# The end of the attention output pipeline and the entry into the experts, reordered, in a one-core layer kernel

### What does this kernel compute?

```python
x = x + attn(layernorm(x))        # state-space heads; ends in (Y * silu(gate)) @ W_out.T
logits = xn @ gate_w.T            # xn = layernorm(x); 8 experts, the two highest are taken
for e in range(8):                # low-rank experts (rank 16) on one shared MLP of width 704
    h_e = silu(xn @ w_up.T + 2*(xn @ up_A[e].T @ up_B[e].T)) * (xn @ w_gate.T + 2*(xn @ gate_A[e].T @ gate_B[e].T))
    ch = c[:, None] * h_e         # c: the softmax weight of expert e for the token, or 0
    mixed = mixed + ch
    low = low + 2 * (ch @ down_A[e].T @ down_B[e].T)
out = x + mixed @ w_down.T + low
```

### What was edited?

In steps 8 and 9, PE keeps the order project_out, logits, turn, turn_logits. In step 9 (`LASTSTEP - 2`) DVE does `moments` and `normalise` of block 7 before `split_low` of block 6; ACT does block 7's high part before the copy `lgT` of block 6. `turn(7)` writes to `ps_g`, free since the last silu, in place of `ps_t`, and waits for `sg_done` in place of `lo_done`. The high part of `db` moves to step 7 on ACT, behind `wd`. POOL's low parts of `da` and `db` wait until all low parts of u are made (`ul_done` 32), and that of `wd` waits for the normalisation of block 6 (`xn_ready` 7). The 12 matmuls of `a_x(0, 0)` move from the head of the experts' stage into PE's step 9 (`experts_in`).

```diff
-        SPLITS = {3: ("bu", "bg"), 4: ("au", "ag", "wu"), 5: ("wg",), 7: ("da", "wd"), 8: ("db",)}
+        SPLITS = {3: ("bu", "bg"), 4: ("au", "ag", "wu"), 5: ("wg",), 7: ("da", "wd", "db")}
+        LOW_PARTS = {3: ("bu", "bg"), 4: ("au", "ag", "wu"), 5: ("wg",)}
...
+        def turned(m):
+            return ps_g if m == NBLK - 1 else ps_t
...
-                at_least(pe, lo_done, m)
+                if m == NBLK - 1:
+                    pe.wait_ge(sg_done, CT * NBLK)
+                else:
+                    at_least(pe, lo_done, m)
...
+            def experts_in():
+                pe.wait_ge(expert_w.lo_done, 5)
+                for b, name in enumerate(("au", "ag")):
+                    pe.wait_ge(x_done, 2 * (NBLK - 1) + b + 1)
+                    for kt in range(KT):
+                        last = three_passes(pe, ps_o[b][:], w[name + "_h"][:, kt, :], w[name + "_l"][:, kt, :],
+                                            x2h[0][:, kt, :], x2l[0][:, kt, :], kt == 0, kt == KT - 1)
+                    last.then_inc(keep["ax_done"], 1)
...
-                if s >= NBLK and live(s - 3):
-                    logits(s - 3)
+                if s == LASTSTEP - 2:
+                    experts_in()
                 if live(s - 1):
                     project_out(s - 1)
-                if s < NBLK and live(s - 3):
+                if live(s - 3):
                     logits(s - 3)
-                if s < NBLK and live(s - 2):
+                if live(s - 2):
                     turn(s - 2)
                 if live(s - 3):
                     turn_logits(s - 3)
-                if s >= NBLK and live(s - 2):
-                    turn(s - 2)
...
+                if live(s - 3) and s != LASTSTEP - 2:
+                    copy_turned(s - 3)
...
+                if s == LASTSTEP - 2:
+                    copy_turned(s - 3)
...
-                for label in SPLITS.get(s, ()):
+                for label in LOW_PARTS.get(s, ()):
                     expert_w.split_lo(pool, label)
+            pool.wait_ge(ul_done, CT * NBLK)
+            for label in ("da", "db"):
+                expert_w.split_lo(pool, label)
+            pool.wait_ge(xn_ready, NBLK - 1)
+            expert_w.split_lo(pool, "wd")
...
-                if live(s - 3):
+                if live(s - 3) and s != LASTSTEP - 2:
                     split_low(s - 3)
...
                     normalise(s - 2)
+                if s == LASTSTEP - 2:
+                    split_low(s - 3)
...
-            a_x(0, 0)
             walk(pe, step)
```

More of the change, by code:

```diff
@@ L1165, in stored, with stage_back @@
         return 16 * sum(len(self.groups(n)) + 2 for n in range(p + 1))
-def stage_back(nc, d, keep, expert_items, routing):
+def stage_back(nc, d, keep, w, expert_items, routing):
     with ExitStack() as ctx:
@@ L1331, in turn @@
                 pe.wait_ge(xn_ready, m + 1)
-                at_least(pe, lo_done, m)
+                if m == NBLK - 1:
+                    pe.wait_ge(sg_done, CT * NBLK)
+                else:
+                    at_least(pe, lo_done, m)
                 for kt in range(KT):
                     for q in range(TPB):
-                        last = pe.transpose(ps_t[kt][:, q * P:(q + 1) * P], xn[:, q, kt * P:(kt + 1) * P], ident)
+                        last = pe.transpose(turned(m)[kt][:, q * P:(q + 1) * P], xn[:, q, kt * P:(kt + 1) * P], ident)
                 last.then_inc(tr_done, 1)
@@ L1376, in _, with copy_turned @@
                     turn_logits(s - 3)
-                if s >= NBLK and live(s - 2):
-                    turn(s - 2)
         @block.scalar
         def _(act):
+            def copy_turned(m):
+                act.wait_ge(l_done, m + 1)
+                at_least(act, lt_done, m)
+                act.activation(lgT[:], ps_l[:], ACT.Copy).then_inc(lT_done, 1)
             for s in range(LASTSTEP):
@@ L1401, in _ @@
                     routing.soften(act, 0, top_at, hot_at)
-                if s < NBLK:
-                    for label in SPLITS.get(s, ()):
-                        expert_w.split_hi(act, label)
-                if live(s - 3):
-                    act.wait_ge(l_done, s - 2)
-                    at_least(act, lt_done, s - 3)
-                    act.activation(lgT[:], ps_l[:], ACT.Copy).then_inc(lT_done, 1)
+                for label in SPLITS.get(s, ()):
+                    expert_w.split_hi(act, label)
+                if live(s - 3) and s != LASTSTEP - 2:
+                    copy_turned(s - 3)
                 if live(s - 2) and live(s + 1):
@@ L1420, in _ @@
                     for kt in range(KT):
-                        last = act.activation(x2h[place(m)][:, kt, :], ps_t[kt][:], ACT.Copy)
+                        last = act.activation(x2h[place(m)][:, kt, :], turned(m)[kt][:], ACT.Copy)
                     last.then_inc(hi_done, 1)
-                if s >= NBLK:
-                    for label in SPLITS.get(s, ()):
-                        expert_w.split_hi(act, label)
+                if s == LASTSTEP - 2:
+                    copy_turned(s - 3)
         @block.gpsimd
@@ L1487, in split_low @@
                 for kt in range(KT):
-                    last = v.tensor_tensor(x2l[place(m)][:, kt, :], ps_t[kt][:], f32(x2h[place(m)][:, kt, :]), ALU.subtract)
+                    last = v.tensor_tensor(x2l[place(m)][:, kt, :], turned(m)[kt][:], f32(x2h[place(m)][:, kt, :]), ALU.subtract)
                 last.then_inc(lo_done, 1)
@@ L1610, in stage_experts @@
             [sc.sem(f"{n}{k}") for k in range(2)] for n in ("x2_in", "msk_in", "w_in", "x1_in", "out_done"))
-        ax_done, mdif_done, amf_done, amh_done, aml_done = (
-            sc.sem(n) for n in ("ax_done", "mdif_done", "amf_done", "amh_done", "aml_done"))
+        mdif_done, amf_done, amh_done, aml_done = (
+            sc.sem(n) for n in ("mdif_done", "amf_done", "amh_done", "aml_done"))
+        ax_done = keep["ax_done"]
         ug0_done, ug1_done, s0_done, s1_done, p0_done, p1_done = (
@@ L2012, in program @@
         routing = Routing(Scope(nc, whole, "rt"), keep["late"])
-        stage_back(nc, d, keep, items, routing)
+        keep["ax_done"] = sm.sem("ax_done")
+        stage_back(nc, d, keep, w, items, routing)
         stage_experts(nc, d, w, keep, routing)
```

### What did one profiled run look like?

How to read it: one execution, slowest core, us unless ns; L and a number is a source line. 1 busy time by engine, 2 the same in 40 slices (tenths; PEclk the granted TensorE clock), 3 DMA queues, 4 the chain that set the end, 5 groups by cost and what they waited for, 6 DMA issues and landing times. The chain is left out here.

```text
span 1902.9 us, 33773 instructions
## 1 busy us (share of the span) xinstructions
PE 1822.7 (96%) x11720; PEld 1608.8 (85%) x11720; DVE 1483.9 (78%) x2529; ACT 1147.5 (60%) x2041; POOL 1382.4 (73%) x1854
## 2 busy tenths in 40 slices
PE   5879999999999999999999999999897999999998
PEld 5867888888888888888888888888785788888887
DVE  7877887888788788788788788786596777777777
ACT  6966666666666666666666666665563433343433
POOL 4877888888888888888888888886452566665665
PEclk9989999999999999999999999999898999999999
DMA  5455343424335233434424343340665211111210
GB/s 164 173 163 142 75 100 87 91 70 108 78 76 113 63 91 93 85 78 99 88 66 99 84 85 79 75 91 13 216 203 205 94 45 55 56 58 53 67 45 23
DMA packets 127952, 178.37 MB, mean 94 GB/s; under 512 B 43792, under 2 KB 67632, under 8 KB 127792
## 3 DMA queue, kind: packets, MB, share of 16 engines
q1 hardware_dynamic: 127792, 176.32, 35.5%
HBM read 134.57 MB, written 41.71 MB: 93 GB/s over the span
## 5 line engine op out<-in xcount | busy, mean ns | idle before, releaser
L440 POOL TENSOR_SCALAR hd_dec<-hd_cum,hd_cumT 128x256 f32<-128x256 f32 (+1 forms) x1024 | 422.8, 432 | 185.7 <-DVE hd_ps_dt L970 183.0
L955 DVE TENSOR_TENSOR hd_bc<-m_bank,hd_bc 128x512 fp32r<-128x512 f32 x512 | 353.2, 691 | 201.2 <-ACT hd_bc L791 139.6
L75 PE MATMUL m_bank<-m_xh,hd_w_h 128*128 128x512 f32 x1024 | 403.3, 394 | 10.2 <-DVE hd_bc L955 10.2
L76 PE MATMUL m_bank<-m_xl,hd_w_h 128*128 128x512 f32 x1024 | 401.9, 392 | 0.0
L77 PE MATMUL m_bank<-m_xh,hd_w_l 128*128 128x512 f32 x1024 | 399.3, 390 | 0.0
L446 POOL TENSOR_TENSOR hd_dec<-hd_dec,hd_mask 128x512 f32<-128x512 f32 x256 | 331.1, 1293 | 21.3
L808 ACT ACTIVATE hd_m_h<-hd_ps_v 128x384 fp32r<-128x384 f32 x256 | 126.0, 492 | 339.6 <-DVE hd_ps_v L970 336.2
L555 PE MATMUL hd_ps_v<-hd_bc 128*128 128x128 f32 (+1 forms) x1536 | 284.0, 262 | 0.7 <-DVE hd_m_l L978 0.6
L555 PE MATMUL hd_ps_dt<-hd_bc 128*128 128x128 f32 (+1 forms) x1536 | 283.3, 262 | 0.0
L555 PEld LDWEIGHTS hd_ps_v<-hd_bc 128*128 128x128 f32 x1536 | 249.4, 190 | 12.0 <-issue 2.2
L572 PE MATMUL hd_ps_v<-hd_m_h,hd_vp 128*64 128x256 f32 (+1 forms) x1024 | 256.9, 251 | 0.0
(11 more groups left out here) (287 smaller groups left out, 4084.3 us busy)
## 6 DMA issues: line engine op xcount, KB each, us to landing
hd_cum<-cum_scratch SPq DMA_DIRECT2D x64, 1024.0 KB, 8.6
hd_w_raw<-w_bc SPq DMA_DIRECT2D x32, 256.0 KB, 7.9
vT_scratch<-hd_vs SPq DMA_DIRECT2D x16, 512.0 KB, 2.9
val_scratch<-hd_vtok SPq DMA_DIRECT2D x16, 512.0 KB, 2.7
hd_vst<-val_scratch SPq DMA_DIRECT2D x128, 64.0 KB, 8.1
hd_vT<-vT_scratch SPq DMA_DIRECT2D x64, 128.0 KB, 6.4
y_scratch<-hd_yst SPq DMA_DIRECT2D x128, 64.0 KB, 2.7
bk_yb<-y_scratch SPq DMA_DIRECT2D x16, 512.0 KB, 6.5
```

The source lines that it names most:

```text
L75: pe.matmul(out, wh, xh, start=start, stop=False, skip_group_check=skip)
L76: pe.matmul(out, wh, xl, start=False, stop=False, skip_group_check=skip)
L440: last = pool.tensor_scalar(dec[t % 3][:, s, c * SEQ:c * SEQ + w], cum[k][:, j, s * SEQ + c * P:(s + 1) * SEQ], ncumT[:, tile, g * GH + j: ...
L955: v.tensor_tensor(bc[t % 2][:, 1, b, :], ps_p[(2 * t + b) % PB][:], f32(bc[t % 2][:, 0, b, :]), ALU.subtract).then_inc(bl_done, 1)
```

### How fast was the old version?

| | us |
|---|---|
| median of 3 runs | 1906.69 (1905.1 to 1908.05) |
| the profiled execution, its own time | 1904.67 |
| its span in the profile | 1902.9 |

### What did the forecast say?

PE's waits for DVE's low part x2l, 12.0 us in three, were taken to bound the pipeline's end. 9.2 us to logits(7) plus 2.4 at the experts' start gave 11.6 us off: 1895.1, range 1892.0 to 1900.0.

### Did it help?

Faster: a run takes 0.67% less time than it did.

The changed kernel runs in 1892.51 us (median of 6 runs, 1891.03 to 1893.79); the kernel before, beside it, in 1905.93 (6 runs, 1903.17 to 1908.05). The ratio is 0.9933, 95% interval 0.9923 to 0.9944: 13.4 us, or 0.7%, faster. The profiled execution of the changed kernel took 1892.77 us with a span of 1891.0, 11.9 less than before's.

A forecast was written before the change was run, and what follows sets the result against it.

The forecast's parts named there:

- POOL's splits: Splits moved later: the last low parts of u end near 1440.05, 4.8 us earlier, at zero cost to DVE.
- project_out(7) ahead of logits(5): PE's order near the pipeline's end: starts at 1441.6, ends 10.2 us earlier, including the splits' 4.8; core of the gain.
- wd just ahead of moments(7): POOL's wd split runs 1446.7 to 1450.2, just before block 7's moments at 1450.5, at zero cost.
- rival 3: wd's split reaches moments(7) and holds DVE for up to 3.5 us: 8.1 us saved, 1898.6; chance 8%.
- Block 7 ahead of block 6: Step 9's new order on DVE and ACT: logits(7) starts at 1460.7, 9.2 us earlier than before.
- From logits(7) to the barrier: Pipeline's end: 4.8 us as before, 3.4 at full clock; last store lands at 1463.3, barrier at 1465.5.
- rival 1: The clock stays full in the tail, from logits(7) to the barrier: 1.4 us more saved, 1893.7; chance 23%.
- The clock, read from gaps: Ahead of logits(7): PE gaps of 1.2, 1.7 and 1.3 us taken as nearer the low clock, so 4.8 us.
- The experts' first products: Experts' start: DVE moves up 2.4 us (1.7 + 0.7) against the barrier; the 12 matmuls in step 9 cost zero.
- Rival 2: The experts' earlier start isn't carried through, held by another wait; only 9.2 us remains: 1897.5; chance 9%.
- Rival 4: Nearly nothing: Rival 2 and rival 3 together, with half clock from 1453 on, leave 3.3 us: 1903.4; chance 6%.
- Rival 5: Experts' stage: POOL's sums shift onto DVE's low part L1979, 0.9 us for each of 48 steps: 1938; chance 4%.

The follow-up runs named there:

- e1: The changed kernel with POOL's low-part splits of da, db and wd back at their old places; ratio 0.9974 to the kernel before, 5.2 us faster.
- e2: The kernel before with only POOL's splits (and ACT's high part of db) moved as in the change; ratio 0.9958, 7.9 us faster.
- e4: The kernel before with only the new order of steps 8 and 9, splits and first products as before; ratio 1.0006, 1.1 us slower.
- e6: The changed kernel with the old order of steps 8 and 9, keeping late splits and early products; ratio 0.9944 to the kernel before, 9.9 us faster.
- e11: The changed kernel with POOL's wd split directly behind da and db, without its wait; ratio 0.9949 to the kernel before, 10.0 us faster.
- e9: The changed kernel with mask loads and the routing's store moved right behind step 7's x2l store; ratio 0.9936 to the kernel before, 12.2 us faster.
- e3: The changed kernel with the 12 matmuls of a_x(0, 0) back at the experts' head; ratio 0.9962 to the kernel before, 8.3 us faster.
- e5: The changed kernel with step 9's 12 matmuls as mere filling, repeated at the experts' head; ratio 0.9962 to the kernel before, 7.1 us faster.
- e10: The kernel of e9 with the last split_low also put ahead of copy_logits(6); ratio 0.9923 to the kernel before, 14.0 us faster.
- e12: The kernel of e9 run once more, unchanged; ratio 0.9938 to the kernel before, 11.9 us faster.
- e7: The changed kernel with mask loads and routing's store moved to mid step 7, ahead of its x2h and x2l stores; ratio 0.9961, 7.3 us faster than before.

### Why was the prediction right, and where two of its steps were not?

The forecast was 1895.1, the time 1892.51: inside the range (1892.0 to 1900.0), near its fast end, and faster as said. Of the 2.6 us between them, 0.8 is the kernel before, which ran in 1905.93 beside the change and not in 1906.69, and 1.8 the gain, 13.4 by the medians against 11.6. The profiles give 9.6 and 2.4 us for the forecast's 9.2 and 2.4.

- **POOL's splits.** Right. xn and the low parts of u take 1.38 and 1.28, and those end at 1438.6, that is 1440.06 on before's clock, against 1440.05 forecast. Residual and statistics beside da and db cost nothing, as taken. e1 and e2 show that this is the main part.
- **project_out(7) ahead of logits(5).** The place was right: it starts at 1439.99 (1441.4; forecast 1441.6). e4 shows that as a gain of its own it doesn't exist: it needs the late splits. The prediction priced it together with them, and said so; but it called it the core of the gain, and 1.7 us at the barrier (e6) is what it is worth beside the other parts.
- **wd just ahead of moments(7).** Right and narrow: it ended at 1448.76, the moments began at 1448.87. e11, where the split meets the moments of block 6 instead, costs 2.9 us at the barrier; rival 3 itself, the split on block 7's moments, was priced at 3.5 and did not occur. The wait earns its place.
- **Block 7 ahead of block 6.** logits(7) starts at 1459.04 (1460.46; forecast 1460.7).
- **From logits(7) to the barrier.** Forecast 4.8 us, measured 4.6, but by two errors that cancel: that this term came out is luck. The clock stayed full up to the copy, the 3.4 us case of rival 1; the copy ended 3.2 us behind logits(7). Nor was before's 4.8 "all at the half clock": its turn_logits(7) took 0.66 us for four, as at full clock; where it ran at the lower one too (e9), it took 1.12. The other step that failed is "lands 2.6 us later, at 1463.3, ahead of the chain by either clock": the 2.6 came from a row with only the x2h store beside it; in the new order the store of block 6 is under way as well, kept by the mask loads. The same store takes 4.1 us, and the barrier comes 1.4 us behind the copy in place of 0.3: 1.1 us lost. e9 shows the landing time go back to 2.6 with the loads moved.
- **The clock, read from gaps.** The argument that gaps of 1.2, 1.7 and 1.3 us would bring the low clock was wrong for this execution and right for e9's and e1's, with the same gaps. e2 has three idle times of 2.50 us ahead of its logits: behind the first (at 1443.9) the windows show 0.66 and 0.77, across the other two 1.00. A gap's length alone did not decide the level in these runs.
- **The experts' first products.** 2.4 us forecast, 2.44 measured, and e3, e5 and e2 (7.05 to 8.66 behind the barrier) against the rest (4.64) confirm it. What the prediction missed is their second effect, entered as "the 12 matmuls in step 9 lie in a gap: zero". They are worth a further 1.7 us at the barrier through the clock (e3), in the executions profiled. It doesn't show as an error, since the 9.2 was summed with a full clock up to there; the price of zero was right and the reason behind it incomplete.
- **The rivals.** Rival 2 fell: the 2.4 us carry through to the third product and, with 76.7 in place of 79.0 us from the barrier to the first z, beyond. Rival 4 did not come; nearly nothing is what the order without its neighbours gives (e4), though by the late low parts of u and not by rivals 2 and 3. Rival 5, a bad phase, fell: the six blocks between the first and the seventh z take 311.1 to 311.2 us in every kernel here, and the DVE line that it named still has its 690 ns.

### What carries over to other kernels?

A wait in a chain of small steps costs more than its length when PE's clock falls behind it (4.8 us of hold, 7.9 us in e2): price a part by the chain with and without its neighbours, since here one part alone gave those 7.9 us, another nothing, and the same one 1.7 us with the others in place. When a chain is shortened, take the landing time of the last store from a row with the traffic that it will meet, not from one with nearly idle DMA engines. In this kernel a long POOL instruction cost nothing beside DVE work that reads PSUM, and beside the small steps of a normalisation it held the chain until its end (2.15 us for a step of 0.16 in e11).

### What did the hardware show that was not expected?

- PE's granted clock fell in e1 and e9 and not in the changed kernel behind the same idle times to 0.02 us (1.22, 1.67, 1.48 us), and in the experts' drain in some profiles and not in others, with the same instructions, for 0.8 to 1.5 us where it did.
- Twelve matmuls whose result nobody reads kept the clock at 1.00 through the tail and made the chain up to the last copy 2.8 us shorter (e5's against e3's). In e1, e9, e10 and e12 the same filling kept it at 1.00 under logits(6) and turn(7), but not under logits(7).
- A store of 512 KB landed in 2.6 us (e9) or in 4.1 us (the changed kernel), issued at the same place of the chain, by the other traffic; the one before it in 5.8 or 8.0.

The Trainium skill (TensorE: Matmul & The Clock Gate, "What's actually happening") ties the half rate to a window without activity. The rows of e3, e4 and e7 agree in so far as the clock fell behind idle times of 3.2 to 4.1 us; those of e1 and e9, where it fell in a stretch with no idle time above 1.67 us and matmuls and transposes in between, do not fit that, and the measurement decides.
